# A two-layer recurrent kernel: one scan over two states, reordered steps on the vector engine, and scatters spread over the attention units

## The diff under test

The two scans of a unit become one of 1024 elements over both states. So that the second state starts from zero, its first dA is 0: the exponential for the second state covers the rows 1 to 511, and where the buffer was overwritten by a scan in place (the unit w-2 is one of `DVE_UNITS`), ACT first copies a zero to that element. DVE's steps for the jobs are put in another order: the first step of a softplus, the multiplication and the experts' product now stand between a unit's scan and its product; the second and third steps of a softplus follow the product, the second of all, then the third; the slot of a softplus or a centring is freed after the next unit's scan, except in the last unit and where the next unit holds a multiplication (`at_once`). The centring does each of its steps for both blocks before the next step. In layer 0 the scatters after the first of a batch wait for a row maximum each, so that one is issued per attention unit, from the fourth unit to the eighteenth.

```diff
-                def scatter():
+                def scatter(b=None):
                     for j in range(NBLK):
                         for k in range(TOPK):
+                            if b is not None and j + k > 0:
+                                pool.wait_ge(max_ok.sem, max_ok.value(b, j * TOPK + k + 3))
+                                pool.sem_inc(alone_p, 1)
                             g.indirect_dma_start(
...
-                        scatter()
+                        scatter(b)
...
+                link(g.memset(reset[:, :], 0.0))
...
-                                for k in range(2):
-                                    ins = a.activation(psH[:, w % 2, k, :], dt[:, m, :], ACT.Exp,
-                                                       scale=al[:, d, m, 2 * j + k:2 * j + k + 1])
-                                dA_ok.raised_by(ins)
+                                if (w - 2) % W in DVE_UNITS:
+                                    a.activation(psH[:, w % 2, 1, 0:1], reset[:, :], ACT.Copy)
+                                a.activation(psH[:, w % 2, 0, :], dt[:, m, :], ACT.Exp,
+                                             scale=al[:, d, m, 2 * j:2 * j + 1])
+                                dA_ok.raised_by(a.activation(psH[:, w % 2, 1, 1:S], dt[:, m, 1:S], ACT.Exp,
+                                                             scale=al[:, d, m, 2 * j + 1:2 * j + 2]))
...
+                def soften_one(pl, m):
+                    o = psP[:, pl.slot("dt", m), :]
+                    dve.wait_ge(sl_ok.sem, pl.ph(sl_ok, M, softened(pl, m)))
+                    counted(pl, s1, v.scalar_tensor_tensor(o, one[:, m % 2, :], 1.0, o, ALU.subtract, ALU.subtract))
+                def soften_log(pl, m):
+                    o = psP[:, pl.slot("dt", m), :]
+                    dve.wait_ge(s1.sem, pl.ph(s1, M, softened(pl, m)))
+                    counted(pl, s2, v.scalar_tensor_tensor(o, lg[:, m % 2, :], ln1[:, 0:1], o, ALU.subtract, ALU.subtract))
+                def soften_add(pl, m):
+                    dve.wait_ge(s2.sem, pl.ph(s2, M, softened(pl, m)))
+                    counted(pl, dt_ok, v.tensor_tensor(dt[:, m, :], dt[:, m, :], psP[:, pl.slot("dt", m), :], ALU.add))
+                def soften_end(pl, m):
                     s = pl.slot("dt", m)
...
+                    dve.wait_ge(dt_ok.sem, pl.ph(dt_ok, M, softened(pl, m)))
                     dve.sem_inc(free[s].sem, 1)
...
-                    for n in range(2):
-                        j, o = 2 * i + n, psP[:, s, n * D:(n + 1) * D]
+                    rows = [(2 * i + n, psP[:, s, n * D:(n + 1) * D]) for n in range(2)]
+                    for j, o in rows:
                         v.bn_stats(bnst[:, j, :], o).then_inc(stat_ok.sem, 1)
+                    for j, o in rows:
                         dve.wait_ge(stat_ok.sem, stat_ok.value(b, j + 1))
...
+                    for j, o in rows:
                         dve.wait_ge(mean_ok.sem, mean_ok.value(b, j + 1))
...
+                def finishes(d, kind, idx, at, w):
+                    return kind == "y" and at + FINISH_LAG == w and (idx < M - 1) == (d == 1)
+                def release(pl, w):
+                    for kind, idx, at in JOB_UNITS[pl.d]:
+                        if kind == "dt" and at + SOFT_LAG == w:
+                            soften_end(pl, idx)
+                        if kind == "out" and at + NORM_LAG == w:
+                            s = pl.slot(kind, idx)
+                            centre_end(pl.b, idx, s)
+                            free[s].n += 1
+                def at_once(d, w):
+                    return w == W - 1 or any(finishes(d, *x, w + 1) for x in JOB_UNITS[d])
...
-                                for k in range(2):
-                                    ins = v.tensor_tensor_scan(h[:, k, :], psH[:, w % 2, k, :], dBu[:, w % NB, k, :], 0.0,
-                                                               ALU.mult, ALU.add)
-                                scan_ok.raised_by(ins)
+                                both = lambda x: x.rearrange("p k s -> p (k s)")
+                                scan_ok.raised_by(v.tensor_tensor_scan(both(h), both(psH[:, w % 2, :, :]),
+                                                                       both(dBu[:, w % NB, :, :]), 0.0, ALU.mult, ALU.add))
+                                if w >= 1 and not at_once(d, w - 1):
+                                    release(pl, w - 1)
+                                for kind, idx, at in JOB_UNITS[d]:
+                                    if kind == "dt" and at + SOFT_LAG == w:
+                                        soften_one(pl, idx)
+                                    if finishes(d, kind, idx, at, w):
...
+                                        mul_ok.raised_by(multiply(idx, pl.slot(kind, idx), pl.done(kind, idx)))
+                                if w == PRODUCT_AT[d]:
+                                    dve.wait_ge(sil_ok.sem, pl.ph(sil_ok, 1, 1))
+                                    hT_ok.raised_by(v.tensor_tensor(hs[:, :], hs[:, :],
+                                                                    psP[:, pl.slot("eh", 0), CAP:2 * CAP], ALU.mult))
                                 if w in DVE_UNITS:
                                     dve.wait_ge(scan_ok.sem, pl.ph(scan_ok, W, w + 1))
...
-                                        soften(pl, idx)
+                                        soften_log(pl, idx)
+                                for kind, idx, at in JOB_UNITS[d]:
+                                    if kind == "dt" and at + SOFT_LAG == w:
+                                        soften_add(pl, idx)
                                     if kind == "out" and at + NORM_LAG == w:
...
+                                if at_once(d, w):
+                                    release(pl, w)
```

More of the change, by code:

```diff
@@ L1140, in layer1_mixer @@
         ln1 = sb("ln1", [P, 1])
+        reset = sb("reset", [P, 1])
         xT = sb("xT", [P, KD, S + 2 * (TAPS - 1)])
@@ L1840, in _, with softened @@
                 v = nc.vector
-                def soften(pl, m):
-                    s = pl.slot("dt", m)
-                    n = m + 1 if pl.b is None else m - 1 if m >= 2 else m + 3
-                    o = psP[:, s, :]
-                    dve.wait_ge(sl_ok.sem, pl.ph(sl_ok, M, n))
-                    counted(pl, s1, v.scalar_tensor_tensor(o, one[:, m % 2, :], 1.0, o, ALU.subtract, ALU.subtract))
-                    dve.wait_ge(s1.sem, pl.ph(s1, M, n))
-                    counted(pl, s2, v.scalar_tensor_tensor(o, lg[:, m % 2, :], ln1[:, 0:1], o, ALU.subtract, ALU.subtract))
-                    dve.wait_ge(s2.sem, pl.ph(s2, M, n))
-                    counted(pl, dt_ok, v.tensor_tensor(dt[:, m, :], dt[:, m, :], o, ALU.add))
-                    dve.wait_ge(dt_ok.sem, pl.ph(dt_ok, M, n))
+                def softened(pl, m):
+                    return m + 1 if pl.b is None else m - 1 if m >= 2 else m + 3
+                def soften_one(pl, m):
[10 more added lines that the diff above has]
+                def soften_end(pl, m):
+                    s = pl.slot("dt", m)
+                    dve.wait_ge(dt_ok.sem, pl.ph(dt_ok, M, softened(pl, m)))
                     dve.sem_inc(free[s].sem, 1)
@@ L1876, in centre, with centre_end @@
                                                ALU.mult).then_inc(dev_ok.sem, 1)
+                def centre_end(b, i, s):
                     dve.wait_ge(dev_ok.sem, dev_ok.value(b, 2 * i + 2))
@@ L1910, in _ @@
                                 for kind, idx, at in JOB_UNITS[d]:
-                                    if kind == "y" and at + FINISH_LAG == w and (idx < M - 1) == (d == 1):
+                                    if finishes(d, kind, idx, at, w):
                                         s = pl.slot(kind, idx)
-                                        if idx == 0:
-                                            dve.wait_ge(z_ok.sem, pl.ph(z_ok, 1, 1))
-                                        ins = multiply(idx, s, pl.done(kind, idx))
-                                        mul_ok.raised_by(ins)
                                         dve.wait_ge(mul_ok.sem, mul_value(pl, idx))
@@ L1935, in _ @@
                                     if kind == "dt" and at + SOFT_LAG == w:
-                                        soften(pl, idx)
+                                        soften_log(pl, idx)
+                                for kind, idx, at in JOB_UNITS[d]:
+                                    if kind == "dt" and at + SOFT_LAG == w:
+                                        soften_add(pl, idx)
                                     if kind == "out" and at + NORM_LAG == w:
-                                        s = pl.slot(kind, idx)
-                                        centre(b, idx, s, pl.done(kind, idx))
-                                        free[s].n += 1
+                                        centre(b, idx, pl.slot(kind, idx), pl.done(kind, idx))
```

(3 more changed lines are left out.)

9 lines of the change are left out of this document (6 added, 3 removed).

## The computation

```python
dt = softplus(dbl[..., :RANK] @ dt_w.T + dt_b)          # one value per row and channel
dA  = exp(dt[..., None] * A)                            # one per row, channel and state
dBu = (dt * xc)[..., None] * Bm[:, :, None, :]
h = dA_t * h + dBu_t                                    # over the 512 rows, from h = 0
y_t = sum over the states of h * C_t
out = (y + xc * D) * silu(z) @ out_w.T
```

## Where the time went without the edit

| | |
|---|---|
| runs, us | 6578.07, 6592.43, 6746.95; median 6592.43 |
| the profiled execution, us | 6586.84 |
| its span (first to last instruction), us | 6584.9 |
| busy over the span, us | PE 5418.9, DVE 4893.3, POOL 3970.9, ACT 3640.5 |
| dBu on POOL, L1810 | 1024 instructions, 2490.8 us |
| scans on DVE, L1903 | 2048 instructions, 1491.6 + 894.3 us |
| products with C, DVE L1909 and POOL L1800 | 783.6 and 972.2 us |
| mean granted clock of PE | 0.894 of full |

### Its profile

How to read it: one execution, slowest core, us unless ns; L and a number is a source line. 1 busy time by engine, 2 the same in 40 slices (tenths; PEclk the granted TensorE clock), 3 DMA queues, 4 the chain that set the end, 5 groups by cost and what they waited for, 6 DMA issues and landing times. The chain is left out here.

```text
span 6584.9 us, 89999 instructions
## 1 busy us (share of the span) xinstructions
PE 5418.9 (82%) x28532; PEld 3543.1 (54%) x28696; DVE 4893.3 (74%) x6379; ACT 3640.5 (55%) x6206; POOL 3970.9 (60%) x2171
## 2 busy tenths in 40 slices
PE   6888888888888885788788788887888878878876
PEld 4555555555555553555455455555555555545553
DVE  4454555454444544999999999999999999999984
ACT  3444455444444443665665666666666666666651
POOL 1111121111111115999999999999999999999970
PEclk9999999999999997888888889888888988988887
DMA  2000100000000104332422423324223233242237
GB/s 107 29 23 19 34 18 18 18 17 17 17 18 17 33 11 148 105 111 80 134 89 81 135 85 111 105 87 128 87 90 125 87 113 104 80 134 85 95 117 259
DMA packets 276758, 522.33 MB, mean 79 GB/s; under 512 B 69386, under 2 KB 165008, under 8 KB 274994
## 3 DMA queue, kind: packets, MB, share of 16 engines
q1 hardware_dynamic: 241650, 493.06, 22.4%
q0 software_dynamic: 22560, 10.09, 0.8%
q10 hardware_dynamic: 12064, 13.17, 0.6%
HBM read 444.73 MB, written 107.19 MB: 84 GB/s over the span
## 5 line engine op out<-in xcount | busy, mean ns | idle before, releaser
L1810 POOL TENSOR_TENSOR m_dBu<-m_u,m_BC 128x1024 f32<-128x1024 f32 x1024 | 2490.8, 2552 | 6.1 <-issue 3.3
L1712 ACT ACTIVATE m_psH<-m_dt,m_al 128x512 f32<-128x512 f32 x2048 | 1326.5, 681 | 921.3 <-DVE m_hC L1909 595.9
L1574 PE MATMUL m_psY<-m_ident,m_hC 128*128 128x128 f32 x8192 | 1226.1, 308 | 506.4 <-DVE m_hC L1909 447.8
L1903 DVE TENSOR_TENSOR_SCAN m_psH<-m_psH,m_dBu 128x512 f32<-128x512 f32 x1280 | 1491.6, 1211 | 78.5 <-ACT m_psH L1712 44.4
L1574 PEld LDWEIGHTS m_psY<-m_ident,m_hC 128*128 128x128 f32 x8192 | 1087.7, 160 | 763.5 <-DVE m_hC L1909 562.1
L1800 POOL TENSOR_TENSOR m_hC<-m_hh,m_BC 128x1024 f32<-128x1024 f32 x384 | 972.2, 2532 | 173.0 <-DVE m_hh L1903 171.6
L1483 PE MATMUL m_psP<-m_xT,m_wi 128*128 128x512 f32 x2112 | 995.5, 617 | 67.5 <-DMA m_wi<-m_BC 61.1
L1903 DVE TENSOR_TENSOR_SCAN m_hh<-m_psH,m_dBu 128x512 f32<-128x512 f32 x768 | 894.3, 1206 | 24.3 <-DVE m_yo L1875 11.9
L482 POOL TENSOR_SCALAR sb_rstd<-sb_mv 128x4 f32<-128x4 f32 x33 | 7.6, 231 | 1484.2 <-DVE sb_mv L642 1484.2
L1909 DVE TENSOR_TENSOR m_hC<-m_psH,m_BC 128x1024 f32<-128x1024 f32 x640 | 783.6, 1224 | 80.5 <-DVE m_psH L1903 2.0
L1483 PEld LDWEIGHTS m_psP<-m_xT,m_wi 128*128 128x128 f32 x2112 | 399.9, 199 | 509.0 <-issue 500.9
(11 more groups left out here) (276 smaller groups left out, 7733.0 us busy)
## 6 DMA issues: line engine op xcount, KB each, us to landing
m_BC<-mixer_inputs SPq DMA_DIRECT2D x264, 1024.0 KB, 7.4
m_wi<-conv_weights SPq DMA_DIRECT2D x128, 512.0 KB, 3.2
expert_rows<-sb_empty SPq DMA_DIRECT2D x8, 1156.0 KB, 14.7
sb_xa<-x SPq DMA_DIRECT2D x17, 512.0 KB, 6.3
m_xT<-xn_feature_major SPq DMA_DIRECT2D x17, 512.0 KB, 4.9
m_wz<-f_win SPq DMA_DIRECT2D x17, 512.0 KB, 4.1
mixed_rows<-m_yo SPq DMA_DIRECT2D x17, 512.0 KB, 9.7
sb_xr<-x SPq DMA_DIRECT2D x16, 512.0 KB, 5.5
```

The lines of the kernel that those rows point to most:

```text
L1574: ins = t.matmul(psY[:, i * P:(i + 1) * P], hC[:, v % NC, k, i * P:(i + 1) * P], ident[:, :], start=False, stop=(j == SUM_ORDER[-1] and k ...
L1712: ins = a.activation(psH[:, w % 2, k, :], dt[:, m, :], ACT.Exp, scale=al[:, d, m, 2 * j + k:2 * j + k + 1])
L1810: dBu_ok.raised_by(g.tensor_tensor(dBu[:, w % NB, :, :], u[:, m % 2, :].unsqueeze(1).to_broadcast([P, 2, S]), BC[:, j, 0, :, :], ALU.mult))
L1903: ins = v.tensor_tensor_scan(h[:, k, :], psH[:, w % 2, k, :], dBu[:, w % NB, k, :], 0.0, ALU.mult, ALU.add)
```

## Timing with the edit

Run time went down by 1.1%.

The changed kernel takes 6512.12 us in the median (6507.01 to 6519.74, three runs) against 6592.43, 80 us less. One of the three runs of the kernel before, 6746.95, lies 2.6% above the fastest of them and is left out of the ratio, which is 0.989, 95% interval 0.9867 to 0.9914: 73 us against the mean of the other two, 6585.25. Between the profiled executions (6586.84 and 6519.74) it is 67.1. The forecast was 6518, 74 us less than the median.

A forecast was written before the change was run, and what follows sets the result against it. DVE sets the pace, POOL close behind, each 95% busy. Savings of 10.2 us a batch less 5.6 given back leave 4.6, times 16 is 74 us: 6518 us; 8 in 10 range 6425 to 6600.

The forecast's parts named there:

- one scan, 64 units: A 1024-element scan was put at 2.274 us, saving 0.056 us in each of 64 units, 3.6 us a batch.
- pair at d=0, w=4: Two softpluses at d=0, w=4 would take 4.0 us instead of 4.96, 0.2 hidden, saving 1.1 us a batch.
- centring, and the expert product's wait: Reordered centring saves 1.8 us a batch; at d=0, w=18 the expert product's wait for ACT's Silu loses 0.95.
- multiplications with the wait at w=28: Multiplications and an expert product's end wait save 0.9 us; the multiplication at d=1, w=28, waiting for PE, loses 0.9.
- wait at w=31: At d=0, w=31 the softplus waits for ACT's logarithm with the product now behind it: 1.2 us a batch lost.
- resets: 640 one-element ACT activations, 0.15 us each, counting only at four chain points: 0.6 us a batch lost.
- The rival in which the chains move along: PE's runs start earlier with DVE, the returns vanish, all 163 us come: 6429 us; chance 0.18.
- The cheap scan: Rival: the long scan takes 1.75 us and POOL's 12.57 us is the limit: 201 us gained, 6391; chance 0.05.
- the slower case: Rival: layer 0's spread scatters each hold DVE for 0.97 us, 159 us lost: 6751 us; chance 0.05.
- the eaten gain: Rival: waits for ACT and PE cost twice the 5.6 us, nothing of the gain is left: 6590; chance 0.17.
- Point 1: At d=0, w=10 DVE waits for ACT behind PE; the convolution starts when it did before, losing 1.7 us a batch.
- The sign of being wrong: Wrong if the mixer batch is at 226 us, or a layer 0 batch changes by more than 1 us.

The follow-up runs named there:

- the scan alone: Kernel before with only the one scan over both states and the reset, DVE's order and layer 0 as before: ratio 0.9965 to the kernel before.
- feeding PE: Changed kernel with products of zeros put on PE ahead of its longer pauses: ratio 0.9862 to the kernel before.
- The four pieces: Changed kernel with the gate product on DVE split into four pieces of 512: 6550.06 us in one run.
- the move to POOL: Changed kernel with the gate product at d=1, w=10 issued by POOL in place of DVE: ratio 0.9832 to the kernel before.

## Review

### Why the prediction was right, and where it was not

By its own steps, us per batch. Measured is the change of the units' pitches in the mean; the 0.045 that the longer scan saves in every unit stands in the first row and is taken out of the others:

| step | predicted | measured |
|---|---|---|
| one scan, 64 units | -3.6 | -2.9 |
| softplus at d=1, w=4, 6, 30 | -2.3 | -2.3 |
| softplus in POOL units (w=27; d=1, w=29) | -0.5 | -0.5 |
| pair at d=0, w=4 | -1.1 | -0.7 |
| centring, and the expert product's wait (w=18, 20) | -0.85 | -1.3 |
| multiplications with the wait at w=28 | 0 | -0.5 |
| wait at w=10 | +1.7 | +1.1 |
| wait at w=31 | +1.2 | +1.2 |
| waits at d=0 and d=1, w=4 | +0.2 | -0.5 |
| resets | +0.6 | in the others, 0.3 by leaving them out |
| gate product at d=1, w=10 | not seen | +1.7 |
| d=1, w=17, 21 and 31 | not seen | +0.9 |
| sum | -4.6 | -3.9 |

*The mechanism held in the main.* DVE saves about what was worked out, and gives part of it back as waits for ACT and PE at the named places: 7.1 us of such waits in the seventh batch, where 2.6 stood before. The rival in which the chains move along (163 us) fails with the result, and the scan alone keeps 1.3 of its 2.9 us. The cheap scan, the slower case and the eaten gain (6590) did not come either.

*Point 1 was mis-sized.* The slot came 0.70 later (18.27 against 17.57), not 0.9, so the convolution started 0.39 earlier and 1.0 was lost in batches at full clock; where the clock fell behind the longer pause, 2.7. The prediction had no term for the clock; feeding PE gave 1.2 us a batch back. But the mixer's mean granted clock is 0.87 before and after the change, and the mean batch stands 2.6 us above the shortest before and 2.8 after, so in the sum the clock took little from the gain: 0.2 by this reckoning. Single places did move: of the 0.9 at d=1, w=17, 21 and 31 in the table, 0.6 goes when PE is fed.

*The term that was missing is the gate product.* The prediction took the earlier trace rows to say that POOL's 12.57 us of idle time was room for DVE. But 4.57 of it is the time in which DVE is catching up after the gate product, and the product ends when POOL runs dry. What DVE gains on POOL ahead of that point, 0.8 at each of two softpluses, is lost there: 1.7 us, by which the product stands longer in the mean (7.043 and 8.705), since it ends at the same distance behind POOL in all 32. The four pieces and the move to POOL bear it out. The rule on two SBUF inputs was quoted, for the scatters alone; the one instruction in the mixer that it describes was not looked at.

*The sum came out near by luck, because errors cancelled*: 2.6 us of returns not seen and 1.1 of savings too high (scan, pair) stand against 2.9 in the rows where less was lost than foretold. The forecast of 6518 was closer than its reasons.

*One small slip*: the multiplications and the end wait add up to 3 x 0.21 + 0.2 = 0.83, not 0.9, and the batch that everything was worked out from was among the shortest: it lost 4.2 us, the mean batch 3.9.

*Layer 0* gave nothing, as foretold: its batch changed by 0.17 us in this pair of profiles. The sign of being wrong, 1 us a batch, could not have been read from one pair, since the ten profiles with one and the same layer 0 differ by up to 3.1 us a batch; the means over fourteen profiles, 2220.7 and 2220.6 us for 15 batches, are what carries it. The slower rival, 159 us, falls.

### What to carry to other kernels

Where two engines stand at 95%, look for the instruction at which one must wait for the other to run dry: gains made ahead of it can be lost there, here 1.7 us a batch. A step that is moved ahead of other work pays only if its input is ready; if it waits, it takes what stands behind it into the wait, and moving it back helped here only as far as the next such wait. Try a move with both of a queue's releases written down, not only the one that the profile names.

### What the runs showed of the hardware that was not expected

- A DVE product of 2048 with both inputs in SBUF takes 7.0 or 8.7 us in the mean beside a busy POOL, and ends 2.16 us after POOL's last instruction in all 32 cases; in four pieces the first takes 6.85 to 7.33 and the rest 0.68.
- Layer 0 starts the mixer at 2538.8 to 2586.7 us in profiles of kernels that differ only in the mixer: 48 us between runs of the same layer 0, with a mean granted clock of 0.95 and 0.94. Differences of under 1% of this kernel are better read from one stage of the trace than from the whole time, and small ones from single units.
